# A graph-network kernel with an eigendecomposition: reflector products run beside the merges, more filler columns

## The diff under test

Three edits. (1) With three chunks the filler goes from 2,816 to 3,328 columns a step. (2) `turn` is split: in the steps in which four chunks are left before and after, the first two of the four transposes of XV are placed at the two earlier filler places of the step; the rest stays at its end. (3) Of the seven rounds on the reflectors' factors, rounds 4 to 6 (counted from 0) and the product with the vectors (`weigh`) move from `read_tridiagonal` into the block of `merge_levels`: two rounds ahead of its first level on TensorE, the last round and the weighting behind the rows of the first level. For that the factors move from `vecT` to `back` and the transposed vectors into `ones_k`, `tau` and `G`.

```diff
-    FILL = {4: (0, 0, 0), 3: (1024, 1024, 768), 2: (1280, 1024, 640), 1: (1280, 768, 640)}
+    FILL = {4: (0, 0, 0), 3: (1024, 1280, 1024), 2: (1280, 1024, 640), 1: (1280, 768, 640)}
...
                 fill(FILL[C - c0][0])
+                chunks = range(first(k - 1), C) if b and j == 0 else ()
+                early = len(chunks) == C - c0 == C
+                if early:
+                    may_turn(b)
+                    turn(b, 0, chunks[:1])
                 update(b, j, c0, 0)
...
                 fill(FILL[C - c0][1])
+                if early:
+                    turn(b, 0, chunks[1:2])
                 update(b, j, c0, 1)
...
                 fill(OPEN if k in OPENINGS else FILL[C - c0][2])
-                if b and j == 0:
-                    turn(b, first(k - 1))
+                if chunks:
+                    may_turn(b)
+                    turn(b, 0, chunks[2:] if early else chunks)
+                    turn(b, 1, chunks)
...
+        self.vT = [m.ones_k[:], m.tau[:, 0:3 * P], G[:, 0:2 * P], G[:, 2 * P:3 * P]]
+        self.X, self.M, self.MT, self.XM = (m.back[:, :, lo * P:hi * P] for lo, hi in ((0, 1), (1, 2), (2, 3), (0, 2)))
...
+EARLY = 4
...
-            for i in range(4):
-                multiply(i)
+            for i in range(EARLY):
+                factors.multiply(pe, bank, i, masked)
             pe.wait_ge(diag_ready, 3)
...
-            for i in range(4, SQUARINGS + 1):
-                multiply(i)
-            for n, b in enumerate(blocks):
-                pe.wait_ge(product_taken, C * (SQUARINGS + 2) + n + 1)
-                nc.tensor.matmul(bank[:, b, b * P:], X[:, b], vT[:, b, b * P:], start=True, stop=True).then_inc(product_ready, 1)
...
         @block.tensor
         def _(pe):
+            for i in range(EARLY, SQUARINGS):
+                factors.multiply(pe, ps, i)
             for l, size in enumerate(LEVELS):
...
                 t.then_inc(rows_ready, 1)
+                if l == 0:
+                    factors.multiply(pe, ps, SQUARINGS)
+                    factors.weigh(pe, ps)
                 layer0.tensor(pe, l)
                 pe.wait_ge(s_ready, l + 1)
+                if l == 0:
+                    pe.wait_ge(factors.taken, C * (SQUARINGS + 4))
...
         @block.scalar
         def _(act):
+            for i in range(EARLY, SQUARINGS + 1):
+                factors.take_round(act, ps, i)
+            for b in factors.blocks:
+                factors.take(act, m.back[:, b, b * P:], ps[:, b, b * P:], -1.0)
             for l in range(len(LEVELS)):
                 layer0.scalar(act, l)
```

More of the change, by code:

```diff
@@ L284, in _, with may_turn @@
                 nc.tensor.matmul(A[:, c, :], m.ident[:], m.lap[:, c, 0:N], start=True, stop=True, skip_group_check=True)
-            def turn(blk, c0):
-                lo, hi = region(blk - 1)
+            def may_turn(blk):
                 upto = min(blk * LAG, STEPS)
                 pe.wait_ge(g_ready, upto)
[L290 to L294, removed]
                 pe.wait_ge(other_ready, upto)
@@ L298, in turn @@
                     pe.wait_ge(turned_taken, 2 * (blk - 1))
-                for c in range(c0, C):
-                    t = nc.tensor.matmul(turned(1, hi - lo)[:, c * P:(c + 1) * P], WV[:, c, lo:hi], m.ident[:], start=True, stop=True)
-                t.then_inc(turned_ready, 1)
+            def turn(blk, side, chunks):
+                lo, hi = region(blk - 1)
+                for c in chunks:
+                    out = turned(side, hi - lo)[:, c * P:(c + 1) * P]
+                    if side:
+                        t = nc.tensor.matmul(out, WV[:, c, lo:hi], m.ident[:], start=True, stop=True)
+                    else:
+                        t = nc.tensor.transpose(out, XV[:, c, lo:hi], m.ident[:])
+                    if c == C - 1:
+                        t.then_inc(turned_ready, 1)
             def fill(columns):
@@ L369, in _ @@
                 fill(OPEN if k in OPENINGS else FILL[C - c0][2])
-                if b and j == 0:
-                    turn(b, first(k - 1))
+                if chunks:
+                    may_turn(b)
+                    turn(b, 0, chunks[2:] if early else chunks)
+                    turn(b, 1, chunks)
             pe.wait_ge(parts_ready, STEPS + 1)
             nc.tensor.matmul(PS1[:, ES:RIGHT], m.ones[:], parts[:, ES:RIGHT], start=True, stop=True).then_inc(sums_ready, 1)
-            turn(blocks, C - 1)
+            may_turn(blocks)
+            turn(blocks, 0, (C - 1,))
+            turn(blocks, 1, (C - 1,))
             pe.wait_ge(turned_taken, 2 * blocks)
@@ L661, with __init__, multiply, weigh @@
            64: (0, 0, 2, 2, 2, 2, 2), 128: (0, 0, 2, 2, 2, 2, 2, 2), 256: (0, 0, 2, 2, 2, 2, 2, 2), 512: (0, 0, 2, 2, 2, 2, 2, 2)}
-def read_tridiagonal(nc, m):
+class Factors:
+    def __init__(self, nc, ctx, m):
+        self.nc, self.m, self.copied = nc, m, 0
+        self.ready, self.taken = sems(nc, ctx, "r_ready r_taken")
+        G = m.G[:].rearrange("p k f -> p (k f)")
+        self.vT = [m.ones_k[:], m.tau[:, 0:3 * P], G[:, 0:2 * P], G[:, 2 * P:3 * P]]
+        self.X, self.M, self.MT, self.XM = (m.back[:, :, lo * P:hi * P] for lo, hi in ((0, 1), (1, 2), (2, 3), (0, 2)))
+        self.blocks = list(range(C))[::-1]
+    def multiply(self, pe, bank, i, masked=None):
+        nc, m, X, M, MT, XM = self.nc, self.m, self.X, self.M, self.MT, self.XM
+        for n, b in enumerate(self.blocks):
+            if i == 0:
+                pe.wait_ge(masked, n + 1)
+            pe.wait_ge(self.taken, C * (i + 1) + n + 1)
+            unit, power, turned_power = (bank[:, b, lo * P:(lo + 1) * P] for lo in range(3))
+            if i == 0:
+                nc.tensor.matmul(power, MT[:, b], M[:, b], start=True, stop=True)
+                nc.tensor.matmul(unit, m.ident[:], M[:, b], start=False, stop=False, skip_group_check=True)
+                nc.tensor.matmul(unit, m.ident[:], m.ident[:], start=False, stop=True, skip_group_check=True)
+            elif i < SQUARINGS - 1:
+                nc.tensor.matmul(bank[:, b, 0:2 * P], MT[:, b], XM[:, b], start=True, stop=False, skip_group_check=True)
+                nc.tensor.matmul(unit, m.ident[:], X[:, b], start=False, stop=True, skip_group_check=True)
+            else:
+                nc.tensor.matmul(unit, MT[:, b], X[:, b], start=True, stop=False, skip_group_check=True)
+                t = nc.tensor.matmul(unit, m.ident[:], X[:, b], start=False, stop=True, skip_group_check=True)
+            if i < SQUARINGS:
+                t = nc.tensor.matmul(turned_power, M[:, b], MT[:, b], start=False, stop=True, skip_group_check=True)
+            t.then_inc(self.ready, 1)
+    def weigh(self, pe, bank):
+        for n, b in enumerate(self.blocks):
+            pe.wait_ge(self.taken, C * (SQUARINGS + 2) + n + 1)
+            self.nc.tensor.matmul(bank[:, b, b * P:], self.X[:, b], self.vT[b], start=True, stop=True).then_inc(self.ready, 1)
+    def take(self, act, out, in_, scale=1.0):
+        self.copied += 1
+        act.wait_ge(self.ready, self.copied)
+        self.nc.scalar.activation(out, in_, ACT.Copy, scale=scale).then_inc(self.taken, 1)
+    def take_round(self, act, bank, i):
+        parts = lambda t: t.rearrange("p (a q) -> p a q", a=2)[:, :, 0:P]
+        for b in self.blocks:
+            if i < SQUARINGS - 1:
+                self.take(act, self.m.back[:, b, 0:3 * P], bank[:, b, 0:3 * P])
+            elif i == SQUARINGS - 1:
+                self.take(act, parts(self.m.back[:, b]), parts(bank[:, b]))
+            else:
+                self.take(act, self.X[:, b], bank[:, b, 0:P])
@@ L667, in read_tridiagonal @@
+EARLY = 4
+def read_tridiagonal(nc, m, factors):
     with ExitStack() as ctx:
-        step, diag_ready, rows_ready, alpha_ready, cut_loaded, root_done, scaled, masked, product_ready, product_taken = sems(
-            nc, ctx, "t_step t_diag_ready t_rows_ready t_alpha_ready t_cut_loaded t_root_done t_scaled t_masked t_product_ready "
-                     "t_product_taken")
+        step, diag_ready, rows_ready, alpha_ready, cut_loaded, root_done, scaled, masked = sems(
+            nc, ctx, "t_step t_diag_ready t_rows_ready t_alpha_ready t_cut_loaded t_root_done t_scaled t_masked")
+        product_taken = factors.taken
@@ L674, in read_tridiagonal @@
         ocol, vals = sb("ocol", C), sb("vals", 9, C)
-        vT, gram = sb("vT", C, N), sb("gram", C, P)
-        X, M, MT, XM = (m.vecT[:, :, lo * P:hi * P] for lo, hi in ((0, 1), (1, 2), (2, 3), (0, 2)))
+        gram = sb("gram", C, P)
+        vT, M, MT, product_ready = factors.vT, factors.M, factors.MT, factors.ready
         V = lambda c, b: m.refl[:, c, b * P:(b + 1) * P]
@@ L712, in _ @@
                 t.then_inc(product_ready, 1)
-            def multiply(i):
-                for n, b in enumerate(blocks):
[L716 to L732, removed]
-            for i in range(4):
-                multiply(i)
+            for i in range(EARLY):
```

(14 more changed lines are left out.)

## The computation

```python
    L = jnp.diag(deg) - A
    L_norm = d_inv_sqrt[:, None] * L * d_inv_sqrt[None, :]
    _, U = jnp.linalg.eigh(L_norm)
    agg = jnp.einsum('mn,bnd->bmd', U.T, features)
    h = jax.nn.relu(agg @ W1 + b1)
    out = h @ W2 + b2
    return jnp.einsum('nm,bmd->bnd', U, out)
```

## Where the time went without the edit

| what | before |
| --- | --- |
| time, median of 3 runs | 3764.06 us (3758.56 to 3767.33) |
| the profiled execution: time, span | 3763.15 us, 3761.2 us |
| busy over the span: PE, DVE, ACT, POOL | 3040.4, 3063.1, 966.6, 1237.5 us |
| first copy of the sums (L563) with three chunks, with two | at 640.4 and at 1194.0 us |
| granted clock 124 to 640 us (mostly four chunks) | 0.50 |
| granted clock 640 to 1190 us (three chunks), PE busy | 0.71, 522.27 of 550 us |
| granted clock 1190 to 1600 us (two chunks), PE busy | 0.95, 355.08 of 410 us |
| granted clock 1600 to 2014 us (one chunk), PE busy | 0.99, 339.28 of 414 us |
| filler matmuls, 820 to 1180 us: 512 columns, 256 columns | 500 ns, 362 ns (means) |

### One profiled run, no edit

One profiled execution on the slowest core, in us unless ns is written; L12 is line 12 of the kernel. 1 busy time (PEld: TensorE's weight loads), 2 busy tenths in 40 slices (PEclk: granted clock), 3 DMA queues, 4 the chain that ended last, 5 costly groups with the idle time before them and its releaser, 6 DMA issues. The chain is left out here.

```text
span 3761.2 us, 82984 instructions
## 1 busy us (share of the span) xinstructions
PE 3040.4 (81%) x23141; PEld 1950.2 (52%) x23141; DVE 3063.1 (81%) x19677; ACT 966.6 (26%) x4260; POOL 1237.5 (33%) x4977
## 2 busy tenths in 40 slices
PE   5888888999999888888887657897979446779885
PEld 4666666555555444444446544454445235657533
DVE  7888888888888999989887888899989968953363
ACT  1222222222222333334344010111111013224303
POOL 2444444444445666667774110110000000001001
PEclk6555555668677999999998578998989778889967
DMA  2000000000000000000002000000000000000001
GB/s 66 2 2 2 2 2 2 2 2 2 2 2 2 2 2 2 2 2 2 2 2 71 1 1 1 1 1 1 1 0 1 0 0 1 0 1 1 1 1 45
DMA packets 23058, 21.99 MB, mean 6 GB/s; under 512 B 3024, under 2 KB 21328, under 8 KB 22096
## 3 DMA queue, kind: packets, MB, share of 16 engines
q1 hardware_dynamic: 22608, 16.81, 1.4%
HBM read 12.61 MB, written 4.19 MB: 4 GB/s over the span
## 5 line engine op out<-in xcount | busy, mean ns | idle before, releaser
L306 PE MATMUL h_vwp<-h_filler 128*128 128x512 bf16 (+2 forms) x2588 | 755.2, 387 | 0.0
L331 PEld LDWEIGHTS h_axp<-h_XV,x 128*128 128x128 bf16 x11514 | 435.0, 107 | 101.0 <-POOL h_XV L388 76.4
L937 PE MATMUL d_acc<-d_h,U 128*128 128x512 f32 x1024 | 463.9, 596 | 0.0
L331 PE MATMUL h_axp<-h_XV,x 128*128 128x4 bf16 x11514 | 425.9, 169 | 31.5 <-POOL h_XV L388 16.2
L397 POOL TENSOR_TENSOR h_root<-urow,h_minus_half 128x1 f32<-128x1 f32 x510 | 277.9, 545 | 375.0 <-DVE urow L563 374.9
L414 ACT ACTIVATE urow<-urow 128x1 f32<-128x1 f32 x510 | 103.6, 203 | 1092.6 <-DVE urow L587 1092.6
L367 PE MATMUL h_unitp<-h_XV,ident 128*128 128x64 f32 x1018 | 257.9, 344 | 144.0 <-POOL h_XV L407 143.5
L367 PEld LDWEIGHTS h_unitp<-h_XV,ident 128*128 128x128 f32 x1018 | 195.2, 238 | 345.3 <-issue 213.0
L358 PEld LDWEIGHTS h_sums<-h_P,ones 128*128 128x128 f32 x1020 | 195.6, 238 | 230.3 <-issue 230.2
L937 PEld LDWEIGHTS d_acc<-d_h,U 128*128 128x128 f32 x1024 | 185.6, 191 | 196.7 <-issue 196.7
L358 PE MATMUL h_sums<-h_P,ones 128*128 128x60 f32 (+3 forms) x1020 | 240.2, 324 | 57.9 <-DVE h_P L541 39.3
(11 more groups left out here) (584 smaller groups left out, 7224.6 us busy)
## 6 DMA issues: line engine op xcount, KB each, us to landing
x<-in_x SPq DMA_DIRECT2D x16, 256.0 KB, 4.3
out<-x SPq DMA_DIRECT2D x16, 256.0 KB, 2.2
cut<-in_c_cut SPq DMA_DIRECT2D x1, 2304.0 KB, 10.1
adj<-in_adj SPq DMA_DIRECT2D x1, 1024.0 KB, 5.0
below<-in_c_below SPq DMA_DIRECT2D x1, 1024.0 KB, 7.8
neps<-in_c_neps SPq DMA_DIRECT2D x1, 1024.0 KB, 8.7
UT<-in_c_ramp SPq DMA_DIRECT2D x1, 1024.0 KB, 10.1
same<-in_c_same SPq DMA_DIRECT2D x1, 448.0 KB, 10.4
```

The costliest lines, as they stand in the source:

```text
L306: nc.tensor.matmul(vwp[:, 0:w], filler[:, 0:P], filler[:, 0:w], start=True, stop=True, skip_group_check=True)
L331: t = nc.tensor.matmul(AX4[:, r, :], splits[version(k) % 2][i][:, c, r * P:(r + 1) * P], XVb[:, c, 2 * XS + 1::68], start=(c == c0 and i = ...
L937: i = nc.tensor.matmul(acc, m.mixT[:, c, r * P:(r + 1) * P], src[:, :, c, :], start=False, stop=(c == C - 1), skip_group_check=True)
```

## Measured

Run time went down by 1.1%.

| what | before | after |
| --- | --- | --- |
| time, median of 4 runs each | 3763.22 us (3758.56 to 3767.33) | 3723.38 us (3718.41 to 3723.87) |
| ratio after to before, 95% interval | | 0.9892 [0.9874, 0.9909] |
| the profiled execution: time, span | 3763.15, 3761.2 us | 3723.77, 3721.8 us |

The account below looks back on a forecast made before the run. With three chunks, TensorE was taken to set the step for much of the time, its clock swinging; at the tridiagonal's read only TensorE and ScalarE work. Sum: 3764 - 28 - 10 - 3 = 3723 us, range 3695 to 3756.

Parts of the forecast that it names:

- first term: Stage with three chunks, steps 128 to 255: the denser filler holds the high clock most of the time, -28 us.
- Three chunks: Steps 128 to 255: 512 more filler columns a step keep TensorE's clock mostly high, -0.22 x 128 = -28 us.
- forecast average step of 4.1 us: Three-chunk stage, mean over plain and longer update steps after the change: 4.1 us, against 4.32 before.
- The plain step: Three-chunk step without extra work: about 3.75 us, with an estimated 0.1 us of the added columns visible at the high clock.
- The rival in which the clock goes on swinging: Three-chunk stage: filler costs its full 0.28 us in 128 steps, +36 us, ending at 3787 us; chance of slower 0.08.
- its price of 0.28 us a step: TensorE time of 512 more columns a step, from means of 500 ns per 512-column filler and 362 per 256-column one.
- The read of the tridiagonal: End of the read: 12 us of TensorE and ScalarE work alone moves beside VectorE's first merge level; -10 us net.
- 2 back: First merge level: two rounds precede the rows VectorE needs first and may start at the low clock; 2 us lost.
- Spread transposes: Transposes spread over seven blocks: an allowance of -3 us, without a row.

## Afterwards

### Why the prediction was right

The forecast was 3723 us as the sum of three terms, and 3723.38 us was measured; the mechanism of each term was seen, and each had nearly its size. That the sum is right to 0.4 us is luck: four executions of the changed kernel lie between 3718.4 and 3723.9 us, and with the same 3,328 columns two profiled executions, of this kernel and of the one before with the added filler alone, had the first term's stage at 525.4 and 519.1 us.

**Three chunks, forecast -28 us: measured -28.2 us.** This is the main cause of the outcome. With 512 more filler columns a step TensorE's clock stays at 2.4 GHz for most of the stage: its mean went from 0.72 to 0.89 (low for 116 us in place of 311) and the stage from 553.6 to 525.4 us. The added filler put alone into the kernel before took it from 3765.4 to 3738.0 us; its profiled execution, which was faster (3727.0 us), had the stage at 519.1 us and 0.92. With the filler alone put back to its old columns, the changed kernel took 3746.9 us, with the stage at 543.9 us and 0.75. The forecast average step of 4.1 us is the measured one (525.4 / 128 = 4.10). Inside it sizes were off. The plain step (one without an update) was forecast at 3.75 us, with 0.1 us of the 512 columns showing at the high clock; it measured 3.56 to 3.69 us, the same as before the change: TensorE waits 0.42 us for GpSimd in a plain step, and the 256 columns ahead of that wait cut it to 0.32. Even with 1,024 more columns than before the step grew by only about 0.02 us. And the clock was expected to hold most of the time without a place where it would not: in each block of 16 steps it still falls as a rule once, behind the steps that add the pending updates, and the steps that follow take 4.5 us where low steps took 4.2 before.

The rival in which the clock goes on swinging and the columns cost 36 us did not happen, but its price of 0.28 us a step was near the measured one where the clock is low, 4.53 less 4.20 us. The working behind it was not right: it took both additions as a 256-column matmul that grows to 512 (twice 0.138 us), but one of the two places gets a 256-column matmul more, which by the same means of 500 and 362 ns makes 0.50 us.

**What the forecast did not see.** It took the gain for one of the mean step. The plain steps at the end of the blocks gave only 15.8 of the 28.2 us. About 4.75 us lie in a single step: the 8,192 filler columns that are spent at step 130 to raise the clock took 6.38 us at the low clock before and 3.62 us now, because the clock is already high when they come. And 7.6 us lie in the fourth step of the blocks, which adds the last of the pending updates and keeps TensorE busy: at the high clock it takes 4.56 us, at the low one up to 6.6, and five of eight took over 5.5 us before, one after. It also did not see that half of the addition is enough: with 3,072 columns the stage took 520.7 us and the kernel 3718.5 us.

**The read of the tridiagonal, forecast -12 us and 2 back: measured -11.1 us.** From the last step to the first transposes of the merges took 90.75 us before and 79.68 after; the number did not move when the filler was put back (79.68), and the filler alone left it at 90.59. About 1.1 us came back, 0.5 of it as a longer wait of VectorE for its rows behind the two rounds that now precede them and 0.6 ahead of the last copy of the read. TensorE's wait in the first level went from 16.19 to 14.61 us only, though 4.2 us of matmuls were put there: behind them the diffusion's first 32 matmuls ran mostly at the high clock, in 3.80 us in place of 6.83. It was VectorE, and not TensorE, that set when the first transposes began.

**Spread transposes, forecast -3 us without a row: measured -3.0 us in the steps that they act on**, seven turns at 6.19 instead of 6.62 us. The whole four-chunk stage gained 2.1 us, because one block of 16 steps took 0.6 us more: before the change one of its steps took 4.26 us, at a mean clock of 0.93 (497 to 501 us), and after it the same step took 5.25 us at 0.50. Why the clock rose there in the one trace and not in the other stays open.

The stages with two chunks and with one, which the change does not touch, took 2.8 us more; between the other profiled executions they varied by at least as much (439.4 to 443.5 and 376.5 to 381.6 us).

### What to carry to other kernels

Here filler on TensorE was paid from waits: while the step had a wait that the columns fitted into, they cost next to nothing at the full clock, and what they bought is that the clock fell less often. Look at it in windows of a few microseconds, not in the mean: the mean clock of 0.72 was a swing between 0.50 and 1.00. An addition of 256 columns a step nearly ended the swing in the plain steps (520.7 us for the stage), while 1,024 raised the mean clock further, from 0.87 to 0.95, and gained no time (521.3 us). Look, too, at which steps the low clock hits: a step that keeps TensorE busy lost 2 us to it (6.52 against 4.56 us), a plain one 0.5 (4.20 against 3.66). And work that two engines do alone at the end of a stage is worth moving beside a stage that a third engine sets, if the trace shows a wait there that is longer than the work.

### What the runs showed that was not expected

Before the change the clock fell in the middle of plain steps, behind windows in which TensorE was busy for 3.33 of 4 us and its wait ahead of the rows' matmul, the longest of a step there, was 0.42 us. No long idle stretch stood in front of it.

The same filler put where the clock is low costs 0.3 us a step and where it is high 0.00 us, so the sign of such a change hangs on whether the clock holds. The executions of one kernel spread: in the changed kernel over 19.0 us with 2,816 columns (six executions), 12.6 with 3,072, 5.5 with 3,328 and 2.3 with 3,840 (four each). It does not follow from the columns only: in the kernel before it is 11.0 us with 2,816 (nine executions) and 12.4 with 3,328 (four).
